# Filling k_spread by transfers of 8 partitions in place of masked copies

### What is the reference?

```python
h = layer_norm(x) * (t_emb @ w_scale) + t_emb @ w_offset
q = (h @ wq / sqrt(d)).reshape(b, l, 16, 8).transpose(0, 2, 1, 3)
k = (h @ wk).reshape(b, l, 16, 8).transpose(0, 2, 1, 3)
v = (h @ wv).reshape(b, l, 16, 8).transpose(0, 2, 1, 3)
q, k = rotary_pos_emb(q), rotary_pos_emb(k)
a = softmax(einsum('bhik,bhjk->bhij', q, k))
y = einsum('bhij,bhjv->bhiv', a, v).transpose(0, 2, 1, 3).reshape(b, l, d)
x = x + y @ wo
x = x + gelu(layer_norm(x, mlp_ln_scale) @ w1) @ w2
```

### What does the change do?

The mask and all masked copies go. POOL zeroes both k_spread buffers once. In each step SyncE waits for kT (and for the earlier readers of the buffer) and starts 16 transfers, SBUF to SBUF, each of 8 partitions x 512 tokens, into the block of its head. TensorE waits for all 16 to land before the first logits, and ScalarE before it overwrites kT.

```diff
+            def place_k(m, u, reuse):
+                sp.wait_ge(s_kT, m + 1)
+                if reuse:
+                    sp.wait_ge(s_log, ST * (m - 1))
+                for h in range(HEADS):
+                    rows = slice(HEAD_DIM * h, HEAD_DIM * (h + 1))
+                    sp.dma_start(k_spread[u][rows, h, :], kT[rows, :]).then_inc(s_spread, 16)
+            sp.wait_ge(s_kzero, 1)
+            place_k(0, 0, False)
+            sp.wait_ge(s_kzero, 2)
+            place_k(1, 1, False)
+            for m in range(2, STEPS):
+                place_k(m, m % 2, True)
...
             def body(m, u, reuse, ahead2, ahead3):
                 rotate_add(m + 1)
-                spread(m + 1, 1 - u, reuse)
                 if ahead3:
                     add_offset(m + 3, 1 - u, True)
...
             x_inv_sigma(0, 1, 1)
+            nc.gpsimd.memset(k_spread[0][:, :, :], 0.0).then_inc(s_kzero, 1)
             pool.wait_ge(s_mod, 2)
             add_offset(0, 0, False)
...
             add_offset(1, 1, False)
-            spread(0, 0, False)
+            nc.gpsimd.memset(k_spread[1][:, :, :], 0.0).then_inc(s_kzero, 1)
             add_offset(2, 0, True)
             rotate_add(1)
             x_inv_sigma(5, STEPS, 4)
-            spread(1, 1, False)
...
-                act.wait_ge(s_spread_p, m)
-                act.wait_ge(s_spread_a, m)
+                act.wait_ge(s_spread, 16 * HEADS * m)
                 nc.scalar.activation(kT[:, :], bank_qk[:, 512:1024], ACT.Copy).then_inc(s_kT, 1)
...
                 exponentiate(m, 1)
-                spread(m + 1, 1 - u, 0, 2)
                 place_v(m + 1, 1 - u, reuse)
                 exponentiate(m, 2)
-                spread(m + 1, 1 - u, 2, ACT_HEADS)
                 exponentiate(m, 3)
...
                     pe.wait_ge(s_qT, m + 1)
-                    pe.wait_ge(s_spread_a, m + 1)
-                    pe.wait_ge(s_spread_p, m + 1)
+                    pe.wait_ge(s_spread, 16 * HEADS * (m + 1))
```

More of the change, by code:

```diff
@@ L45, with build @@
 V_BLOCK = HEADS * V_COLS
-ACT_HEADS = 7
-def build(nc, x, cond, w_scale, w_offset, wqk, wv, wo, ln_scale, w1, w2, rope, head_mask, identity, out):
+def build(nc, x, cond, w_scale, w_offset, wqk, wv, wo, ln_scale, w1, w2, rope, identity, out):
     ctx = ExitStack()
@@ L74, in build @@
         rope_sb = sb("rope_sb", [P, 2, HEAD_DIM])
-        mask_sb = sb("mask_sb", [P, HEADS])
         ident = sb("ident", [P, P])
@@ L147, in build @@
         s_kT = sem("kT_ready")
-        s_spread_a = sem("k_spread_by_act")
-        s_spread_p = sem("k_spread_by_pool")
+        s_kzero = sem("k_spread_zeroed")
+        s_spread = sem("k_spread_landed")
         s_vd = sem("v_diag_ready")
@@ L190, in _ @@
             sp.dma_start(rope_sb[:, :, :], rope).then_inc(s_attn_w, 16)
-            sp.dma_start(mask_sb[:, :], head_mask).then_inc(s_attn_w, 16)
             sp.dma_start(wo_sb[:, :], wo).then_inc(s_attn_w, 16)
@@ L196, in _ @@
             sp.dma_start(w2_sb[:, :, :], w2.rearrange("(c p) n -> p c n", p=P)).then_inc(s_mlp_w, 16)
-            with sp.Fori(0, STEPS) as g:
+            def place_k(m, u, reuse):
[11 more added lines that the diff above has]
+                place_k(m, m % 2, True)
+            for g in range(STEPS):
                 sp.wait_ge(b_res, g + 1)
@@ L344, in _ @@
             x_statistics(1, 3, 2)
-            dve.wait_ge(s_attn_w, 80)
+            dve.wait_ge(s_attn_w, 64)
             rotate_cos(0)
@@ L481, in _ @@
             x_inv_sigma(3, 5, 3)
-            pool.wait_ge(s_attn_w, 80)
             add_offset(1, 1, False)
-            spread(0, 0, False)
+            nc.gpsimd.memset(k_spread[1][:, :, :], 0.0).then_inc(s_kzero, 1)
             add_offset(2, 0, True)
@@ L556, in _ @@
             normalise(1)
-            act.wait_ge(s_attn_w, 80)
             evict_qkT(0, 0, False)
             normalise(2)
-            spread(0, 0, 0, ACT_HEADS)
             def body(m, u, reuse, ahead3):
@@ L721, in _ @@
             transpose_norm(0, False)
-            pe.wait_ge(s_attn_w, 80)
+            pe.wait_ge(s_attn_w, 64)
             project_qk(0, 0)
@@ L792, in _constants @@
     rope = np.stack([np.concatenate([cos, cos], 1), np.concatenate([-sin, sin], 1)], 1)
-    mask = (np.arange(P)[:, None] // HEAD_DIM == np.arange(HEADS)[None, :]).astype(np.float32)
-    return np.ascontiguousarray(rope, np.float32), mask, np.eye(P, dtype=np.float32)
+    return np.ascontiguousarray(rope, np.float32), np.eye(P, dtype=np.float32)
 def kernel(**inputs):
@@ L805 @@
     wq, wk = (np.asarray(inputs[pre + n])[:, order] for n in ("wq", "wk"))
-    rope, mask, eye = _constants()
+    rope, eye = _constants()
     arrays = {
@@ L818 @@
         "rope_in": rope,
-        "head_mask_in": mask,
         "identity_in": eye,
```

### What does the profiler show before the change?

How to read it: one execution, slowest core, us unless ns; L and a number is a source line. 1 busy time by engine, 2 the same in 40 slices (tenths; PEclk the granted TensorE clock), 3 DMA queues, 4 the chain that set the end, 5 groups by cost and what they waited for, 6 DMA issues and landing times.

```text
span 231.1 us, 5153 instructions
## 1 busy us (share of the span) xinstructions
PE 168.1 (73%) x1925; PEld 110.4 (48%) x1925; DVE 143.8 (62%) x362; ACT 118.4 (51%) x210; POOL 99.5 (43%) x118
## 2 busy tenths in 40 slices
PE   0472774876778959769876638522789999999993
PEld 0262642534435537355443323321337668866793
DVE  2448864898987979898899866865631442151111
ACT  2206746939949579498394791210444533354220
POOL 8018899946659458484594730002212221120000
PEclk9997589979997999988999956955579999999999
DMA  5770000000000000000000000000000110111103
GB/s 127 209 212 1 0 0 3 0 4 0 4 0 4 3 0 0 0 0 0 0 3 0 4 0 3 3 0 1 0 0 3 45 45 0 48 45 45 39 6 91
DMA packets 7793, 5.49 MB, mean 24 GB/s; under 512 B 736, under 2 KB 6752, under 8 KB 7776
## 3 DMA queue, kind: packets, MB, share of 16 engines
q1 hardware_dynamic: 7776, 5.26, 8.3%
HBM read 3.16 MB, written 2.10 MB: 23 GB/s over the span
## 4 chain that ended last, share of the span: by engine, by line
PE 37%; DVE 18%; POOL 15%; issue 12%; ACT 9%; DMA 4%; SPq 2%; DVEq 0%; ACTq 0%; POOLq 0%
PE bank_pv L762 12%; PE bank_qk L753 7%; POOL k_spread L463 7%; PE bank_log L753 6%; POOL qk_rot L454 5%; DMA x_sb<-x_in 4%; ACT k_spread L538 4%; DVE eT L275 4%; PE bank_log L655 3%; DVE neg_max L257 3%; DVE shifted L264 3%; ACT v_diag L519 2%; PE bank_qk L640 2%; PE bank_pv L677 2%; PE bank_t L746 2%
## 5 line engine op out<-in xcount | busy, mean ns | idle before, releaser
L655 PE MATMUL bank_log<-k_spread,qT 128*32 128x512 f32 x256 | 37.5, 658 | 13.9 <-ACT k_spread L538 7.7
L463 POOL TENSOR_SCALAR k_spread<-kT,mask_sb 128x512 f32<-128x512 f32 x64 | 43.1, 700 | 0.0
L549 ACT ACTIVATE expd<-shifted 128x512 f32<-128x512 f32 x32 | 20.0, 626 | 38.0 <-DVE shifted L264 34.2
L538 ACT ACTIVATE k_spread<-kT,mask_sb 128x512 f32<-128x512 f32 x56 | 35.7, 708 | 0.0
L275 DVE STREAM_TRANSPOSE eT<-expd 128x512 f32<-128x512 f32 x32 | 22.4, 699 | 12.7 <-PE bank_pv L677 6.5
L762 PE MATMUL bank_pv<-w_sb,gelu 128*128 128x128 f32 x256 | 29.7, 275 | 0.0
L762 PEld LDWEIGHTS bank_pv<-w_sb,gelu 128*128 128x128 f32 x256 | 29.2, 192 | 0.5 <-issue 0.5
L398 DVE TENSOR_TENSOR x_sb<-bank_pv,x_sb 128x512 f32 (+1 forms) x8 | 5.5, 692 | 37.8 <-PE bank_pv L762 37.8
L436 POOL TENSOR_TENSOR veps<-mv,eps_sb 128x4 f32<-128x4 f32 x8 | 1.6, 205 | 59.1 <-DVE mv L378 59.1
L677 PEld LDWEIGHTS bank_pv<-v_diag,eT 128*32 128x32 f32 x1024 | 14.7, 118 | 23.5 <-issue 15.5
L454 POOL TENSOR_TENSOR qk_rot<-rope_a,rope_b 128x1024 f32<-128x1024 f32 x8 | 18.9, 2362 | 15.6 <-DVE rope_b L249 15.6
(11 more groups left out here) (55 smaller groups left out, 235.7 us busy)
## 6 DMA issues: line engine op xcount, KB each, us to landing
block_out<-x_sb SPq DMA_DIRECT2D x8, 256.0 KB, 2.3
w_sb<-w_in SPq DMA_DIRECT2D x2, 256.0 KB, 6.8
x_sb<-x_in SPq DMA_DIRECT2D x1, 256.0 KB, 2.8
wqk_sb<-wqk_in SPq DMA_DIRECT2D x1, 128.0 KB, 2.4
ident<-identity_in SPq DMA_DIRECT2D x1, 64.0 KB, 2.4
cond_sb<-cond_in SPq DMA_DIRECT2D x1, 64.0 KB, 2.3
wsc_sb<-w_scale_in SPq DMA_DIRECT2D x1, 64.0 KB, 2.2
wof_sb<-w_offset_in SPq DMA_DIRECT2D x1, 64.0 KB, 2.7
```

The lines of the kernel that those rows point to most:

```text
L463: last = nc.gpsimd.tensor_scalar(k_spread[u][:, h, :], kT[:, :], mask_sb[:, h:h + 1], 0.0, ALU.mult, ALU.add)
L538: last = nc.scalar.activation(k_spread[u][:, h, :], kT[:, :], ACT.Copy, scale=mask_sb[:, h:h + 1])
L655: last = nc.tensor.matmul(bank_log[t % 2][SEQ * b:SEQ * (b + 1), :], qT[u][:, c:c + SEQ], k_spread[u][:, :, c:c + SEQ], start=True, stop=True)
```

### How long did it take before?

| what | value |
|---|---|
| time, median of 3 (lowest, highest) | 232.54 us (232.21, 232.81) |
| span of the profiled execution | 231.1 us |
| busy: PE, DVE, ACT, POOL | 168.1, 143.8, 118.4, 99.5 us |
| masked copies of k: POOL L463, ACT L538 | 43.1 us (x64), 35.7 us (x56) |
| DVE busy, window 76 to 92 us / 92 to 107 us / 61 to 76 us | 14.48 / 12.94 / 12.59 us |
| first logits matmul (L655) starts | 32.5 us |
| PE idle before the logits, ended by ACT's copies of k | 7.7 us in 3 waits |
| mask_sb load, 8 KB, from issue to landing | 2.1 us |

### What did the forecast say?

The prediction took the loop from kT through k_spread and the logits to the next kT as the bound, VectorE close second; +2.7 at the start - 2 from freed engines + 0.8 for zeroing and landings gave 234.0 us, range 228 to 243.

### Faster or slower?

Slower: a run takes 14.2% more time than it did.

The kernel with the transfers takes 264.58 us (median of 4, 263.17 to 266.02); the kernel before, run beside it, 232.38 us. The ratio is 1.1422, 95% interval 1.1355 to 1.1489: slower by 32 us. The forecast was 234.0 us, with a range up to 243.

The account below looks back on a forecast made before the run.

Parts of the forecast that it names:

- the shape of the link: From kT to the first logits: fifteen issue intervals, a landing of 2.1 us and 0.2 for the wait, 9.4 us.
- the size of an issue: On SyncE, between kT and the logits: transfers issued 0.47 us apart, as for loads whatever their size; 15 x 0.47 us.
- the sum: Whole kernel: +2.7 at the start, -2 from freed engines, +0.8 for zeroing and slower landings; +1.5 us, 234.0 us.
- one loop sets the pace: In the eight attention steps: kT eviction, k_spread filling, first logits and their exponential before the next kT; spread 9.5 us.
- close second limit: In the attention steps: VectorE busy 12.6 to 14.5 us of each 15 to 16 us window.
- 0.3 us a step from the freed engines: In each step: ScalarE, without copies before its third and fourth exponentials, frees VectorE earlier; 2 us over seven steps.
- case for a faster kernel: In the steps: VectorE runs its order without stalls, each step loses 0.8 us; 229.6 us, chance of faster 0.33.
- the start: Before the first logits: 35.2 instead of 32.5 us, 2.7 us later; first hT 1.6 us later, expected hidden by VectorE's statistics.
- the 0.8 us that the sum set aside for zeroing and slower landings: Whole kernel: added for zeroing k_spread and for copies inside SBUF landing somewhat later than loads; 0.8 us.

### Why was the prediction wrong?

**The main cause.** Sixteen transfers out of SBUF were issued one after the other by one engine, 0.667 us apart, between the eviction of kT and the first logits. That link took 12.26 us a step on average, where the masked copies, shared by two engines, took 9.41. Its loop set the pace of every step, and a step went from 15.04 to 18.66 us. Of the 31.3 us that the profiled span grew, 21.7 were lost in six such steps and 7.8 at the start. Halving the number of transfers brought the time from 264.58 to 232.02 us; moving all sixteen, but six of them issued by GpSimd, brought it to 236.69 us. The data moved were not the cause: twice the bytes in the same number of transfers took 261.09 us.

**Right: the shape of the link.** The prediction priced the link as fifteen issue intervals, a landing and the wait, and put it on the path. That form is what the chain of waits shows, and the landing (1.98 us, forecast 2.1) was right.

**Wrong: the size of an issue.** The term that failed is 15 x 0.47 us "whatever their size", taken from loads at the start, which come from HBM. It should have been 15 x 0.667 = 10.0 us, 3 us more in every step. With the source alone changed from SBUF to HBM, an issue of the same transfer fell from 624 to 296 ns and the kernel took 230.76 us (one run). With 16 or 128 partitions out of SBUF the median stayed at 589 and 601 ns, and the kernel at 261 us. So in a burst into SBUF the price followed the source. The trace of before could not show this price: it had no transfer from SBUF into SBUF, and its eight stores of 256 KB from SBUF to HBM cost only 0.38 us an issue. But it did show that "whatever their size" was too strong: behind the first ten loads, two issues held the queue for 0.83 and 4.72 us.

**Missing from the sum: TensorE's clock behind a longer wait.** A step lost 3.6 us, of which the link is 2.85. The other 0.77 us lies behind the wait: from the first logits to the end of the next kT it is 6.40 us on average, against 5.63 before. TensorE is the engine that fills this stretch, 38.3 of 38.4 us in the six steps, against 29.5 of 33.8 before for about as many matmuls. In the changed kernel, windows from 139 us on (stretch, length, busy times of PE, its weight loads, VectorE, ScalarE and GpSimd, then the granted clock and the DMA share and rate):

```profile
139.00:151.00 12.00, 6.11 (x100) 4.19 (x96) 10.85 (x19) 4.22 (x8) 2.34 (x1) 0.95 0.13 23
151.17:157.00 5.83, 5.83 (x66) 2.74 (x70) 1.38 (x2) 0.63 (x1) 0.00 (x0) 0.53 0.01 3
```

The clock is granted at 0.95 up to the landing and at 0.53, close to its lower level of 1.2 GHz, in the logits and transposes that follow a wait of 5.5 us. In the kernel before, a like stretch ran at the full 2.4 GHz:

```profile
93.60:98.20 4.60, 4.24 (x96) 2.06 (x96) 3.63 (x8) 1.48 (x4) 2.38 (x1) 1.00 0.00 0
```

Over all six steps the granted clock from the first logits to the next kT was 0.58 to 0.76 in the changed kernel; before it was 1.00 in five of them and 0.76 in one. The first eight matmuls of the logits took 1.68 to 1.94 us in each of these steps, where they had taken 1.06 in five of six. No run changed the clock alone, so this part is read from rows. The Trainium skill, page "TensorE: Matmul & The Clock Gate", section "Part 1: The HAM clock gate (the "warmup" mystery)", says that the clock has these two levels and that TensorE's own recent activity sets it. The rows agree that it is low after the idle wait.

**Wrong: one loop sets the pace.** The prediction held the loop through k_spread to be the one pace-setter of the kernel before, with VectorE's busy time as a close second limit. It was one of two nearly equal loops. The other runs from one kT through projection, rotation and transposition into the next and has no masked copy in it. In a step of the kernel before it took 15.8 us (start us, us, what; rows of other work are left out):

```profile
67.78 0.59 ACT L532 ACTIVATE kT<-bank_qk 128x512 f32<-128x512 f32 x1
...
70.94 3.68 PE L624 MATMUL bank_qk<-wqk_sb,hT 128*128 128x256 f32 x8
...
74.48 3.16 ACT L538 ACTIVATE k_spread<-kT,mask_sb 128x512 f32<-128x512 f32 x5
...
76.84 1.06 PE L688 MATMUL bank_t<-wo_sb,yT 128*128 128x128 f32 x8
...
77.93 1.06 PE L655 MATMUL bank_log<-k_spread,qT 128*32 128x512 f32 x8
...
79.23 2.35 POOL L454 TENSOR_TENSOR qk_rot<-rope_a,rope_b 128x1024 f32<-128x1024 f32 x1 [3.27 <-DVE rope_b L249]
...
81.64 1.09 PE L640 MATMUL bank_qk<-ident,qk_rot 128*128 128x128 f32 x8 [0.96 <-POOL qk_rot L454]
...
83.56 0.59 ACT L532 ACTIVATE kT<-bank_qk 128x512 f32<-128x512 f32 x1
```

The last masked copy ended at 77.64 us, and TensorE, with other work until 77.90, could not have started the logits much earlier. With one transfer a step instead of sixteen and no copies on ScalarE or GpSimd, the spread was out of the way, and the profiled step still took 14.80 us, against 15.04 before.

**Not settled: 0.3 us a step from the freed engines.** The prediction gave that much to ScalarE, rid of its copies. The kernel with one transfer a step took 232.62 us, ratio 1.0026 (0.9986 to 1.0066): in the whole time they give nothing. Its profiled steps were 0.24 us shorter and its start 1.3 us later, in an execution that was the fastest of ten. The kernel with two issuers had steps of 14.62 us, 0.42 shorter. Fast executions of the kernel before alone lie between 229.85 and 232.54 us, so a gain of 0.3 us a step is neither shown nor excluded. The prediction's case for a faster kernel, 0.8 us a step and 229.6 us, was not reached even with one transfer a step: its ten times are 230.42 to 233.12 us.

**Wrong in part: the start.** The prediction had the first logits 2.7 us later, with the zeroing hidden behind VectorE; they came 7.8 us later. Zeroing a buffer took 6.93 us (estimate 7.1) and pushed the first hT by 1.4 us, but VectorE's statistics did not hide it: the first kT was 2.2 us late, and 0.9 to 2.2 us in the seven kernels with this start. The rest, 5.6 us, is the link: 12.4 us, forecast 9.4, against 6.7 in the first step before, where the copies had no other work between them. This loss remains in the kernel that shares the issues from the second step on, at 236.69 us. Of the 0.8 us that the sum set aside for zeroing and slower landings, the zeroing alone took more, and the landings, 1.98 us, were no slower than a load's.

**Issuing against landing.** The Trainium skill, page "DMA: Bandwidth & Descriptors", section "Issuing engines are not separate DMA queues", says that several issuing engines only save the sequencer's time, usually small relative to the transfer itself. The runs agree that it saves issue time (264.58 to 236.69 us); with transfers of 16 KB the second half is the wrong way round here, 16 x 0.667 = 10.7 us of issuing against a landing of 1.98 us.

### What carries over to other kernels?

Price a burst of small transfers as a number of issues on one engine, and take the price of an issue from a transfer with the same source and target; a load from HBM is not a measure for a copy inside SBUF. Before taking work off an engine, look for the second loop of the step that does not contain it: if it is nearly as long, there is little to gain, and a replacement with a longer latency soon costs more. Where a burst has to stay, try two engines issuing it side by side: here that took the kernel from 264.58 to 236.69 us.

### What did the runs show of the hardware?

- An issue on SyncE of 8 partitions x 2 KB into SBUF took 296 ns (median) with the source in HBM and 624 ns with the source in SBUF, in kernels that differ in nothing else. Most loads at the start took 0.43 us, the stores from SBUF to HBM at the end 0.38 us, both of 128 partitions.
- Out of SBUF into SBUF, an issue with none before it took 0.62 us with 8 partitions, 0.51 with 16 and 0.46 with 128 (from the second step on); behind others in a burst it took 0.62, 0.59 and 0.60.
- GpSimd was busy for 518 ns with an issue of the same copy out of SBUF, less than SyncE.
- In some steps one issue of the burst was longer than the rest: 1.04 us in one of the eight steps of the changed kernel, up to 1.7 us in the others. The cause was not looked for.
